# First-layer input products in three f16 products, first identity load one stage of shift rows earlier, and a reordered middle

**Profile.** One profiled execution on the slowest core, in us unless ns is written; L12 is line 12 of the kernel. 1 busy time (PEld: TensorE's weight loads), 2 busy tenths in 40 slices (PEclk: granted clock), 3 DMA queues, 4 the chain that ended last, 5 costly groups with the idle time before them and its releaser, 6 DMA issues.

```text
span 197.8 us, 2579 instructions; the slowest of 8 cores (194.2 to 197.8 us)
## 1 busy us (share of the span) xinstructions
PE 179.3 (91%) x918; PEld 97.7 (49%) x918; DVE 148.7 (75%) x274; ACT 101.7 (51%) x141; POOL 29.5 (15%) x34
## 2 busy tenths in 40 slices
PE   7978889999989979999999999999999879699971
PEld 7767345377644324334324444354565676345430
DVE  0026689957689776079989999898879869999684
ACT  2002464564599595998860985752252155585010
POOL 4001000029310030003002000130001340650000
PEclk9999999999999999999999999999999969999999
DMA  4899982000434759903904800000000000000022
GB/s 120 178 378 329 307 229 84 2 3 3 81 136 135 296 160 298 377 20 45 371 8 109 316 2 0 2 0 0 0 3 0 0 0 3 0 0 0 2 106 106
DMA packets 6701, 20.81 MB, mean 105 GB/s; under 512 B 737, under 2 KB 1058, under 8 KB 6690
## 3 DMA queue, kind: packets, MB, share of 16 engines
q0 software_dynamic: 2976, 11.53, 17.5%
q1 hardware_dynamic: 3282, 8.06, 13.1%
q10 hardware_dynamic: 432, 1.07, 1.8%
HBM read 19.55 MB, written 1.05 MB: 104 GB/s over the span
## 4 chain that ended last, share of the span: by engine, by line
PE 39%; DVE 23%; issue 5%; ACT 3%; POOL 1%; DVEq 0%; POOLq 0%
PE bank L313 39%; DVE BIG L1106 4%; DVE SUMS L977 3%; DVE NMAX L957 3%; DVE TST L992 2%; DVE EARLY L1104 1%; DVE EARLY L1106 1%; POOL TRSTD L1273 1%; DVE XA L987 1%; ACT QT_RAW L683 1%; DVE XA L1048 1%; DVE BIG L962 1%; DVE EXPS_MORE L1042 1%; ACT EXPS_MORE L669 0%; ACT MSG L658 0%
## 5 line engine op out<-in xcount | busy, mean ns | idle before, releaser
L957 DVE TENSOR_REDUCE NMAX<-bank 128x4 f32<-128x512 f32 x32 | 20.4, 684 | 5.4 <-PE bank L313 5.3
L647 ACT ACTIVATE BIG<-bank,SCALE 128x512 f32<-128x512 f32 x32 | 20.1, 680 | 5.3 <-PE bank L313 5.2
L313 PE MATMUL bank<-EARLY,XN 128*128 128x512 f16 x96 | 21.5, 379 | 0.1
L313 PE MATMUL bank<-BIG 128*128 128x256 f16 (+1 forms) x96 | 19.2, 310 | 2.0 <-DVE KV L929 0.6
L313 PE MATMUL bank<-BIG,QT_RAW 128*128 128x512 f16 x64 | 14.5, 379 | 2.1 <-ACT QT_RAW L683 2.1
L313 PEld LDWEIGHTS bank<-BIG 128*128 128x128 f16 x96 | 8.3, 97 | 14.8 <-issue 4.4
L977 DVE RECIPROCAL SUMS<-bank 128x512 f32<-128x512 f32 x4 | 13.4, 3354 | 2.6 <-PE bank L313 2.6
L313 PE MATMUL bank<-XN,W1A 128*128 128x512 f32 x32 | 15.2, 596 | 0.0
L313 PE MATMUL bank<-MSG,W1M 128*128 128x512 f32 x32 | 14.7, 592 | 0.0
L313 PEld LDWEIGHTS bank<-EARLY,XN 128*128 128x128 f16 x96 | 9.3, 98 | 10.5 <-issue 0.3
L313 PE MATMUL bank<-H,W2T 128*128 128x512 f32 x32 | 14.2, 595 | 0.0
(11 more groups left out here) (191 smaller groups left out, 328.2 us busy)
## 6 DMA issues: line engine op xcount, KB each, us to landing
EARLY<-in_ident_t POOLq DMA_DIRECT2D x2, 2048.0 KB, 10.4
BIG<-in_wu_t POOLq DMA_DIRECT2D x2, 1024.0 KB, 8.6
BIG<-in_wd_t POOLq DMA_DIRECT2D x2, 1024.0 KB, 8.3
XA<-in_x ACTq DMA_DIRECT2D x2, 512.0 KB, 12.4
EARLY<-in_ctx_t SPq DMA_DIRECT2D x2, 512.0 KB, 12.1
EARLY<-in_ctx_in SPq DMA_DIRECT2D x1, 1024.0 KB, 15.9
QT_RAW<-in_wg_t POOLq DMA_DIRECT2D x1, 1024.0 KB, 13.0
EXPS_MORE<-in_wg_t POOLq DMA_DIRECT2D x1, 1024.0 KB, 14.9
```

The lines of the kernel that those rows point to most:

```text
L313: return nc.tensor.matmul(dst, l, r, start=first, stop=last, **kw)
L647: nc.scalar.activation(PT[:, z % 2, p % GP, e, :], src[:], ACT.Exp, scale=SCALE[:]).then_inc(done, 1)
L957: nc.vector.tensor_reduce(NMAX[:, t:t + 2, 2 * p:2 * p + 2], src[:].rearrange("p (t e k) -> p t e k", t=2, k=LAND), AX_X, ALU.max, negate= ...
```

**Starting point.**

| what | before |
|---|---|
| time, median of 3 (lowest to highest) | 199.29 us (199.11 to 199.71) |
| the profiled execution's own time | 199.85 us |
| its span, slowest core | 197.8 us |
| TensorE matmul busy | 179.3 us (91%) |
| VectorE busy | 148.7 us (75%) |
| ScalarE busy | 101.7 us (51%) |
| GpSimd busy | 29.5 us (15%) |
| chain that ended last, by engine | PE 39%, DVE 23%, issue 5%, ACT 3% |

**Computes.**

```python
h = jnp.concatenate([x, msg], axis=1)                  # x: normed input, msg: attention output
h = jnp.einsum('oi,bin->bon', mlp_w1, h) + mlp_b1       # first layer, 512 x 512
h = relu(batchnorm(h))
x = x + tanh(g_xattn[0]) * (mlp_w2 @ h + mlp_b2)        # second layer
x = x + tanh(g_ffn[0]) * einsum('bsd,ed->bse', layernorm(x), identity)
x = x + tanh(g_xattn[1]) * xattn1(layernorm(x), ctx, ctx)
x = x + tanh(g_ffn[1]) * quantised_swiglu(layernorm(x))
```

**Change tried.**

`W1A` (the first layer's weight for the normed input) and `XN` are each split into a high and a low f16 part, scaled by powers of two; the two f32 products of a chunk become three f16 products (high·high, high·low, low·high). The unit of `W1A` comes from its absolute row sums (ScalarE), a product with ones (TensorE) and a chain of small operations (VectorE). The scale of the two parts is multiplied into `W1M` (GpSimd) and taken out in `HSCALE`. The first identity load is issued after the shift rows of stage 0 instead of 1, the second after those of 1 instead of 2, the gate weight's after those of 2. The lists of all engines are reordered from the first sums on.

```diff
 def layer1(h, o):
     to, done = claim("layer1", h, o)
-    if o == 0 and h == 0:
-        pe.wait_ge(w1_in, 16)
+    if o == 0:
+        pe.wait_ge(w1_low, CH)
+        pe.wait_ge(xn_low, CH * (h + 1))
     for c in range(CH):
-        mm(to[:], W1A[:, c, o * P:(o + 1) * P], XN[:, c, half_of(h)], c == 0, False)
+        for a, b in ((0, 0), (0, 1), (1, 0)):
+            mm(to[:], W1_PARTS[:, a, c, o * P:(o + 1) * P], XN_PARTS[:, b, c, half_of(h)], c == a == b == 0, False)
...
+def w1_sum():
+    to, done = claim("w1_sum")
+    pe.wait_ge(w1_chain, 2)
+    mm(to[:, 0:P], ONES[:], WDIAG[:]).then_inc(done, 1)
...
+def high_xn(c, h):          # ScalarE, two before and two within the first exponentials
...
+    nc.scalar.activation(XN_PARTS[:, 0, c, half_of(h)], XN[:, c, half_of(h)], ACT.Copy, scale=2.0 ** X_TOP).then_inc(xn_high, 1)
+def first_weights_rows():   # ScalarE, at pair 4 of the first half's maxima
+    act.wait_ge(w1_in, 16)
+    nc.scalar.activation(H[:, 3, :].bitcast(BF16)[:, 0:CH * HID], flat(W1A), ACT.Abs, accum_out=W1SUM[:]).then_inc(w1_chain, 1)
+def high_w1():              # ScalarE, ahead of the first exponentials
...
+    nc.scalar.activation(W1_PARTS[:, 0], W1A[:], ACT.Copy, scale=W1UP[:]).then_inc(w1_high, 1)
...
+def first_weights_unit():   # VectorE, at pair 7 of the first half's maxima
+    src, done = filled(dve, "w1_sum")
+    nc.vector.tensor_reduce(W1UNIT[:], src[:, 0:P], AX_X, ALU.max).then_inc(done, 1)
...
+    nc.vector.reciprocal(W1UP[:], W1UNIT[:]).then_inc(w1_chain, 1)
...
+def low_w1(c):              # VectorE, around messages(0)
+    dve.wait_ge(w1_high, 1)
+    nc.vector.scalar_tensor_tensor(W1_PARTS[:, 1, c], W1A[:, c], W1UP[:], W1_PARTS[:, 0, c], ALU.mult, ALU.subtract).then_inc(w1_low, 1)
+def low_xn(c, h):           # VectorE, around messages(0) and messages(1)
+    dve.wait_ge(xn_high, CH * h + c + 1)
+    nc.vector.scalar_tensor_tensor(XN_PARTS[:, 1, c, half_of(h)], XN[:, c, half_of(h)], 2.0 ** X_TOP, XN_PARTS[:, 0, c, half_of(h)], ALU.mult, ALU.subtract).then_inc(xn_low, 1)
...
 for k in range(2):
-    pool.wait_ge(nm_in[1 + k], 64)
+    pool.wait_ge(nm_in[k], 64)
...
     pool.dma_start(RAW[IDENTITY_OF][:, c, :], rows(ident_t)[:, c, :]).then_inc(w_in[IDENTITY_OF][k], 16)
+pool.wait_ge(nm_in[2], 64)
 load_weight(GATE_OF, wg_t)
```

Of VectorE's reordered list, two parts that stood ahead of the last residuals now stand behind them:

```diff
 weight_parts(UP_OF, 0, 1)
-weight_parts(GATE_OF, 1, 2)
+residual(1, 0)
 weight_parts(UP_OF, 1, 2)
-residual(1, 0)
-weight_parts(UP_OF, 2, 3)
 residual(0, 1)
 norm_stats(0, XN_OF)
+weight_bound(DOWN_OF)
 norm_shift(0, XN_OF)
 normed(0)
-weight_bound(DOWN_OF)
 residual(1, 1)
 norm_stats(1, XN_OF)
+weight_parts(UP_OF, 2, 3)
+copy_x(0)
...
+weight_parts(GATE_OF, 1, 2)
 normed(1)
```

More of the change, by code:

```diff
@@ L90, in pe_order @@
     beside = [[(("query", 3), 3)], [(("value",), 2)], [(("w1m", 0), 3)], [(("w1m", 1), 2)], [(("bias1",), 3)] + turn(0),
-              halves("ctx_exp", 0, (2, 3)), [(("kv", 0), 2)] + halves("ctx_exp", 1, (3, 2)), [(("kv", 1), 3)]]
+              halves("ctx_exp", 0, (2, 3)), [(("kv", 0), 2)] + halves("ctx_exp", 1, (3, 2)) + [(("w1_sum",), 5)], [(("kv", 1), 3)]]
     for p in range(PAIRS):
@@ L102, in pe_order @@
         order += scores(0, p)
[L103 to L106, removed]
@@ L107, in pe_order @@
-    order += [(("layer1", 1, 0), 6), (("sum", 3), 5), (("w_sums", GATE_OF), 1), (("layer1", 1, 1), 7), (("message", 3), 4)] + layer2(0, 0)
-    order += [(("layer1_message", 1, 0), None), (("layer1_message", 1, 1), None), (("layer1", 1, 2), 6), (("w_sums", UP_OF), 0), (("layer1_message", 1, 2), None), (("layer1", 1, 3), 7), (("layer1_message", 1, 3), None)]
-    order += layer2(1, 0) + layer2(0, 1) + layer2(1, 1)
-    order += [(("xt", 0, 0), 0), (("w_sums", DOWN_OF), 7), (("xt", 0, 1), 1), (("identity", 0, 0), 2), (("identity_rest", 0, 0), None), (("identity", 0, 1), 3), (("xt", 1, 0), 0), (("identity_rest", 0, 1), None), (("xt", 1, 1), 1), (("identity", 1, 0), 4)]
@@ L111, in pe_order @@
-    order += attend(0) + [(("identity_rest", 1, 0), None)] + halves("back", 0, (1, 2)) + [(("identity", 1, 1), 5), (("identity_rest", 1, 1), None), (("keep_warm", KEEP_WARM), None)]
-    order += attend(1) + halves("gate_t", 0, (3, 4)) + halves("back", 1, (1, 2)) + [(("gate", 0), 5)] + halves("up_t", 0, (3, 4)) + [(("up", 0), 6)] + halves("gate_t", 1, (3, 4))
-    order += [(("gate", 1), 7)] + halves("up_t", 1, (3, 4)) + [(("inner_t", 0), 3), (("up", 1), 0)] + halves("down", 0, (1, 2)) + [(("inner_t", 1), 4)] + halves("down", 1, (1, 3))
+    order += [(("sum", 0), 5)] + scores(1, 0) + [(("message", 0), 4)] + turn(3)
@@ new lines, in pe_order @@
+    order += [(("score", 1, 1, 0), 2), (("sum", 1), 5), (("score", 1, 1, 1), 3), (("score", 1, 2, 0), 2), (("layer1", 0, 0), 6), (("score", 1, 2, 1), 3), (("message", 1), 4), (("layer1", 0, 1), 7)]
+    order += scores(1, 3) + [(("layer1_message", 0, 0), None), (("layer1_message", 0, 1), None), (("w_sums", IDENTITY_OF), 0)] + scores(1, 4) + weigh(2) + scores(1, 5)
+    order += [(("layer1", 0, 2), 6), (("layer1_message", 0, 2), None), (("score", 1, 6, 0), 2), (("layer1", 0, 3), 7), (("score", 1, 6, 1), 3), (("layer1_message", 0, 3), None)]
@@ new lines, in pe_order @@
+    order += scores(1, 7) + [(("w_sums", GATE_OF), 1), (("layer1", 1, 0), 6)] + weigh(3) + layer2(0, 0)
+    order += [(("layer1_message", 1, 0), None), (("w_sums", UP_OF), 0), (("layer1", 1, 1), 7), (("layer1", 1, 2), 6), (("layer1_message", 1, 1), None), (("layer1_message", 1, 2), None), (("layer1", 1, 3), 7), (("layer1_message", 1, 3), None)]
+    order += layer2(1, 0) + layer2(0, 1) + layer2(1, 1)
+    order += [(("xt", 0, 0), 0), (("w_sums", DOWN_OF), 7), (("xt", 0, 1), 1), (("identity", 0, 0), 2), (("identity_rest", 0, 0), None), (("identity", 0, 1), 3), (("identity_rest", 0, 1), None)]
@@ new lines, in pe_order @@
+    order += halves("xt", 1, (0, 1)) + [(("identity", 1, 0), 4)] + attend(0) + [(("identity_rest", 1, 0), None)] + halves("back", 0, (1, 2))
+    order += [(("identity", 1, 1), 5), (("identity_rest", 1, 1), None), (("keep_warm", KEEP_WARM), None)] + attend(1) + halves("gate_t", 0, (3, 4)) + halves("back", 1, (1, 2))
+    order += [(("gate", 0), 5)] + halves("up_t", 0, (3, 4)) + [(("up", 0), 6)] + halves("gate_t", 1, (3, 4)) + [(("gate", 1), 7)] + halves("up_t", 1, (3, 4))
+    order += [(("inner_t", 0), 3), (("up", 1), 0)] + halves("down", 0, (1, 2)) + [(("inner_t", 1), 4)] + halves("down", 1, (1, 3))
@@ L171, in batch_program @@
         XN = sb("XN", [P, CH, N])
+        ABS = XN[:].rearrange("p c n -> p (c n)").bitcast(BF16)
         XT = XN[:].rearrange("p c n -> p (c n)").bitcast(F16).rearrange("p (c i t k) -> p c i t k", c=CH, i=2, k=P)
@@ L192, in batch_program @@
         DIAG = early[:, 3 * D:3 * D + P]
+        W1_PARTS = early[:, 0:N].bitcast(F16).rearrange("p (t c n) -> p t c n", t=2, c=CH)
         NMT = early[0:2 * HEADS // GROUPS, 2 * N:3 * N].bitcast(F16).rearrange("p (z n) -> p z n", z=STAGES)
@@ L198, in batch_program @@
         ET = MSG[:].rearrange("p c (t k) -> p c t k", k=P)
-        ABS = QHL[:].rearrange("p t c n -> p (t c n)").bitcast(BF16)
+        XN_PARTS = QHL
         XBF = W1M[:].rearrange("p c n -> p (c n)").bitcast(BF16).rearrange("p (c n) -> p c n", c=CH)
@@ L223, in batch_program @@
         WROW = sb("WROW", [P, 10]); WSUM = sb("WSUM", [P, 4]); WDIAG = sb("WDIAG", [P, P]); WUNIT = sb("WUNIT", [P, 4]); WUP = sb("WUP", [P, 4]); GIDENT = sb("GIDENT", [P, 1])
+        W1SUM = sb("W1SUM", [P, 1]); W1UNIT = sb("W1UNIT", [P, 1]); W1UP = sb("W1UP", [P, 1])
         CMAX = sb("CMAX", [P, CH]); CSUM = sb("CSUM", [P, CH]); CINV = sb("CINV", [P, CH])
@@ L257, in batch_program @@
         nm_part = sem("nm_part"); nm_in = [sem(f"nm_in{z}") for z in range(STAGES)]
+        w1_chain = sem("w1_chain"); w1_high = sem("w1_high"); w1_low = sem("w1_low"); w1m_scaled = sem("w1m_scaled"); xn_high = sem("xn_high"); xn_low = sem("xn_low")
         gates = sem("gates"); bn1 = sem("bn1"); bn2 = sem("bn2")
@@ L472, in layer1_message @@
                     for g in range(GROUPS):
-                        if h == 0:
-                            wait_read(pe, "w1m", g)
+                        if h == g == 0:
+                            pe.wait_ge(w1m_scaled, 1)
                         wait_read(pe, "message", h * GROUPS + g)
@@ L584, in down @@
                 last.then_inc(done, 1)
-            fill = {"value": value, "qbound": qbound, "colsum": colsum, "query": query, "source": source, "key": key, "ktop": ktop, "w1m": w1m, "bias1": bias1,
+            fill = {"w1_sum": w1_sum, "value": value, "qbound": qbound, "colsum": colsum, "query": query, "source": source, "key": key, "ktop": ktop, "w1m": w1m, "bias1": bias1,
                     "select_key": select_key, "select": select, "max": maxima, "turn": turn, "score": score, "message": lambda z: weigh(z, VZ), "sum": lambda z: weigh(z, ONESZ),
@@ L647, in exps @@
                     nc.scalar.activation(PT[:, z % 2, p % GP, e, :], src[:], ACT.Exp, scale=SCALE[:]).then_inc(done, 1)
```

(123 more changed lines are left out.)

**Predicted.** The prediction took TensorE to bound the stretch from the second sums to the second layer's end. It summed 4.4 + 1.0 - 2.2 - 0.7 = 2.5 us faster, giving 196.8 us, range 194.3 to 199.2 us.

**After the run.** Slower: a run takes 1.9% more time than it did.

The changed kernel is slower. Its median is 203.84 us (202.26 to 220.3, 4 runs) against 199.5 us (199.11 to 199.85, 4 runs); the ratio is 1.0189, with a 95% interval of 1.0152 to 1.0226, about 3.8 us.

The account below looks back on a forecast made before the run.

Parts of the forecast that it names:

- The three f16 products save 4.4 us on the engine that bounds: TensorE, ahead of the second layer's end: 48 f16 products (10.75 us) replace 32 f32 records (15.2 us), 4.4 us less.
- The earlier identity load and the new order bring 1 us more: TensorE, second sums to second layer's end and identity step: most of the 1.04 and 0.44 us waits go, 1 us gained.
- The added work on ScalarE and VectorE delays the first sums by 2.2 us: Ahead of or among the first exponentials: weight and input high parts, row sums and small operations cost 2.2 us.
- The tail loses 0.7 us to weight parts moved behind the last residuals: When the identity step ends: two weight parts moved behind the last residuals load VectorE, costing 0.7 us.
- The way to the other side, shift rows delayed by 4 us, 200.8 us: Identity load beside stages 1 and 2's shift rows delays scores 4 us, ending about 200.8 us; slower overall: chance 0.14.

**Why the prediction was wrong.**

The prediction was 196.8 us, a gain of 2.5; the kernel became slower by 3.8 us. **The main cause: the change puts 3 MB of GpSimd's loads in flight at the time when the small shift rows of attention's second stage have to come through.** These rows are four transfers of 4 KB that TensorE's scores wait for. On the slowest core none of their 32 packets moved within 53 to 61 us; in the kernel before all 32 moved there on that core. TensorE waited 5.61 us for them and then ran at half clock (granted clock 0.50), which cost 1.9 us more: 6.76 us for work that took 4.84 us on a core that kept 1.00. By the slowest cores that is 7.1 us lost ahead of the first sums (TensorE's first sums of the exponentials), against 4.4 us gained from there to the end of the second layer, and another 1.1 us lost in the tail behind it. Issuing the identity load early, alone, makes the old kernel slower by 2.6 us (ratio 1.0129). With the identity loads late again and the inverse-smoothing loads ahead of GpSimd's new product, the changed kernel takes 199.57 us, ratio 0.9985, and the first sums are back where they were.

Step by step:

- *The three f16 products save 4.4 us on the engine that bounds.* The mechanism was right, the size a little high: the products' own busy time fell from 15.2 to 11.5 us, 3.7 us. From the first sums to the end of the second layer the mean over the cores fell from 62.3 to 58.5 us, 3.8 us, with all that the new order does in it, where the prediction had 5.4 us with its next step.
- *The earlier identity load and the new order bring 1 us more.* This is the step that failed. It priced the load by what waited for it (VectorE's idle 8.65 us ahead of the identity weight's first bound), and put what it would run beside at nothing in the sum. In the place of 1 us gained, the early load alone made the kernel before 2.6 us slower, and with the rest of the change 7.1 us went on the slowest core, 4.8 us in the mean, ahead of the first sums, where the small rows end the wait. Behind the first sums a part of the gain is there: TensorE's idle time up to the end of the second layer fell from 1.5 us on the slowest core before (1.0 on core 4) to 0.6 us. The new order needs the load early: from first to third sums it took 17.45 us in the mean with the early load and 18.8 to 19.7 us with the late one, while the kernel before, with its own order and the late load, took 17.4 us.
- *The added work on ScalarE and VectorE delays the first sums by 2.2 us.* Wrong in size: with the loads out of the way the first sums start at 65.05, 65.35 and 65.69 us in the mean of three kernels, against 64.92, so 0.1 to 0.8 us. Both engines had idle time that the new work filled: from 50 to 60 us on core 4 VectorE was busy 8.1 us before and 9.1 with it, ScalarE 7.0 and 8.1.
- *The tail loses 0.7 us to weight parts moved behind the last residuals.* The size was nearly right: the stretch behind the second layer took 70.03 against 69.16 us in the mean, 0.9 us. The reason was at least in part another: GpSimd's scaling of the gate moved beside VectorE's half of the last normed input, which took 1.45 us instead of 0.55. With GpSimd's order back the tail fell by 0.3 to 0.5 us; what the rest is was not tried, and the moved weight parts stay possible.
- *The way to the other side, shift rows delayed by 4 us, 200.8 us.* The prediction named this as the strongest rival. It was the right mechanism, but slower as a whole had been given a chance of 0.14, and the delay was too small (4.8 us in the mean, 7.1 on the slowest core), with 2.2 us of added work beside it that was mostly not there. It missed that the product on `W1M` stands in GpSimd's list ahead of the inverse-smoothing loads and pushes them 3.3 us later, in front of the same rows. Putting only these two loads ahead of the product gives 200.72 us, ratio 1.0024, 3.3 of the 3.8 us back with that move alone. It also missed the half clock after the wait.

Why a gain does not remain with both put back: the new order of TensorE and ScalarE was made for the early load. With the load late and the inverse-smoothing loads early, ScalarE waited 3.1 us for it on cores 0 and 4, ahead of the second half's exponentials, and the bound of the identity weight stands ahead of the third sums on TensorE. With TensorE's old order of the first two stages' sums as well, the stretch from first to third sums still took 19.1 to 20.3 us, and the time was 200.27 us, ratio 1.0001. Early, the load delays the rows of stage 1; late, it delays the order built on it. A third place for the load, or the inverse-smoothing loads moved behind all others, was not tried.

The time is set by the slowest core, and this change spread the cores: 195.1 to 201.6 us, where before they lay between 194.2 and 197.8. Two of the eight cores were faster than in the kernel before. The mean rose by 1.9 us, the slowest by 3.8.

**What to carry to other kernels.**

A load moved earlier is priced by what it runs beside as much as by who waits for it: look for small transfers that a bounding engine waits for in the same microseconds, and where there are some, keep megabytes out of their way. On the engine that issues loads, new work in front of an issue moves that issue too, so read its whole list when a wait is put into it. An order tuned to an early arrival can't be judged with the arrival alone put back; here putting back TensorE's order of the first sums too was not enough (ratio 1.0001), as the identity weight's bound still stood ahead of the third sums.

**What the runs showed of the hardware.**

Small transfers of one queue did not slip quickly between the packets of another: on the changed kernel's slowest core four transfers of 4 KB took 7.33 us from the last issue to landing, and none of their 32 packets moved within 53 to 61 us, though the first was issued at 54.66 us. The issuing queue itself was held (0.57 us for an issue became 1.95). The Trainium skill's page "DMA: Bandwidth & Descriptors", section "Queues, rings and completion order", says that each DMA engine goes round its queues and empties a whole packet, typically of 9 to 17 descriptors, from one before it turns to the next. How the 4 KB records of the loads in the profile make up such packets no run here shows, so this trace neither bears that out nor speaks against it. Where the rows were held no run here shows either.

Of two neighbouring cores one waited more than the other. In the changed kernel's profiled execution cores 0, 2, 4 and 6 waited 4.8 to 6.3 us for the shift rows, cores 1, 3, 5 and 7 only 1.6 to 2.4. Windows of cores 4 and 5, 55 to 60 us (the last three columns are granted clock, DMA share and GB/s):

```profile
55.00:60.00 5.00, 4.63 (x27) 2.12 (x24) 4.96 (x11) 4.67 (x9) 0.00 (x0) 1.00 1.00 158
```

```profile
55.00:60.00 5.00, 4.38 (x27) 2.13 (x26) 4.97 (x11) 4.67 (x9) 0.00 (x0) 1.00 0.91 304
```

Both kept their DMA engines busy, and one moved half as much. In the profiled execution core 6 took 200.4 us and core 7 196.1; in another it was 194.2 and 198.6, so for these two it is not the core itself. What makes the difference between neighbours was not measured.

GpSimd's product (the gate's scaling) and VectorE's one-input operation (its half of the last normed input) side by side: 0.55 us became 1.45 to 1.52 us, and both times VectorE ended 0.29 us after GpSimd. The Trainium skill's page "SBUF — State Buffer", section "SBUF: two separate sides", says that GpSimd and some VectorE operations share a pair of ports that one holds for a whole instruction; the 1.26 us of the product beside it agree with that, as the operation took 0.90 to 0.97 us longer beside it.
